# A second accumulator bank for one scan group, and the last token tile combined by TensorE

## What was changed

Group 6 accumulates in bank 1 and group 7 in bank 0; the first sum of group 7 now waits for group 5 to be taken, as the semaphore count says, and no longer for group 6; `finish_group` of group 6 stands one pair later in VectorE's list. The output tiles 4 to 7 lie in banks 2, 4, 5, 6, and the steps in which parts of `project_out` run are set anew. Tile 7 is combined on TensorE, like the others, with a semaphore for each of its 8 gathers: rows 0 to 5 stand ahead of the wait for group 7, rows 6 and 7 after the last parts of tiles 4 to 6. ScalarE makes 8 more diagonals; of the last four copies from PSUM VectorE has tiles 5 and 7, ScalarE 4 and 6.

```diff
@@ -162,7 +162,7 @@
         def dA_light(n):
 
             return ROW[n % 2][:] if n % NS else dA[:, 0]
-        OUT = [PS[i][:, 0:DM] for i in (4, 5, 6, 7, 1, 2, 4, 5)]
+        OUT = [PS[i][:, 0:DM] for i in (4, 5, 6, 7, 2, 4, 5, 6)]
 
 
         ld_x, ld_x1, ld_gate, ld_in, ld_par, ld_wx, ld_wdt, ld_wout = map(
@@ -196,6 +196,7 @@
             sem, "t_ok xc_ok gu_ok th_ok gt_ok hh_ok ye_ok yc_ok".split())
         tick = sem("tick")
         g_ld = [sem(f"g_ld{i}") for i in range(4)]
+        g_end = [sem(f"g_end{k}") for k in range(K)]
         z_ps, z_ok, c8_eq, c8_pr, c8_ok = map(sem, "z_ps z_ok c8_eq c8_pr c8_ok".split())
         dg_ok, cb_ok, cb_out, o_ps, fin, o_st = map(sem, "dg_ok cb_ok cb_out o_ps fin o_st".split())
 
@@ -219,8 +220,12 @@
         ZERO_DMAS = 16
 
         Z_BANK = [PS[i] for i in (0, 1, 2, 3, 1, 2, 4, 5)]
-        PROJ = {9: (4, 0), 11: (4, 1), 13: (5, 0), 15: (5, 1), 21: (6, 0), 23: (6, 1), 25: (7, 0), 26: (7, 1),
-                27: (4, 2), 28: (5, 2), 29: (6, 2), 30: (7, 2)}
+        PROJ = {9: (4, 0), 10: (4, 1), 20: (5, 0), 21: (5, 1), 24: (6, 0), 25: (6, 1), 26: (4, 2), 27: (5, 2),
+                28: (7, 0), 29: (7, 1), 30: (6, 2), 31: (7, 2)}
+
+        def acc_of(g):
+
+            return PS[1] if g == G2 else Y_ACC
         block = ctx.enter_context(nc.Block())
 
         def at(t, i):
@@ -306,10 +311,10 @@
                 sp.wait_ge(y_st[j], 16 * (PAIRS // 2 + 1) + 16)
             sp.dma_start(x_sb[:], x_t).then_inc(ld_res, 16)
             for t in range(NT):
-                if t < NT - 1:
-                    sp.wait_ge(cb_out, t + 1)
+                if t in (5, 7):
+                    sp.wait_ge(fin, t // 2 - 1)
                 else:
-                    sp.wait_ge(fin, K + 1)
+                    sp.wait_ge(cb_out, t + 1 if t < 5 else NT - 2)
                 sp.dma_start(out_t[:, t], x_sb[:, t]).then_inc(o_st, 16)
             sp.wait_ge(o_st, 16 * NT)
 
@@ -389,7 +394,7 @@
                 for k in range(K):
                     pool.indirect_dma_start(
                         rows[t % 4][:, k, :], None, slot_y,
-                        bass.IndirectOffsetOnAxis(ap=slot_r[:, t * K + k:t * K + k + 1], axis=0)).then_inc(g_ld[t % 4], 16)
+                        bass.IndirectOffsetOnAxis(ap=slot_r[:, t * K + k:t * K + k + 1], axis=0)).then_inc(g_ld[t % 4] if t < NT - 1 else g_end[k], 16)
 
         @block.vector
         def _(dve):
@@ -606,10 +611,10 @@
                 nc.vector.tensor_tensor(ring[n % len(ring)] if ring else hc[:, j], H[:], bc[:, bass.ds(n, 1), 1].rearrange("p a l -> p (a l)"),
                                         ALU.mult).then_inc(hc_ok, 1)
 
-            def finish_group(g):
+            def finish_group(g, bank=None):
 
                 dve.wait_ge(acc_ok, (g + 1) * NS + C)
-                nc.vector.scalar_tensor_tensor(at(u_g, g), at(u_g, g), at(d_col, g), Y_ACC[:], ALU.mult, ALU.add).then_inc(y_out, 1)
+                nc.vector.scalar_tensor_tensor(at(u_g, g), at(u_g, g), at(d_col, g), (bank or Y_ACC)[:], ALU.mult, ALU.add).then_inc(y_out, 1)
                 dve.wait_ge(y_out, g + 2)
                 nc.vector.tensor_tensor(at(u_g, g), at(u_g, g), at(z_sb, g), ALU.mult).then_inc(yz_ok, 1)
 
@@ -712,23 +717,16 @@
             pair0(G2, QG - 1, NS, hc_end, (G3,))
             pair0(G3, 0, 2 * NS, hc_end)
             pair0(G3, 1, 2 * NS, hc_end)
-            finish_group(G2)
-            for q in range(2, QG - 1):
+            pair0(G3, 2, 2 * NS, hc_end)
+            finish_group(G2, acc_of(G2))
+            for q in range(3, QG - 1):
                 pair0(G3, q, 2 * NS, hc_end)
             pair0(G3, QG - 1, 2 * NS, hc_end, ())
             finish_group(G3)
 
-            t = NT - 1
-            dve.wait_ge(ld_res, 16)
-            dve.wait_ge(g_ld[t % 4], (t // 4 + 1) * 16 * K)
-            for k in range(K):
-                if k:
-                    dve.wait_ge(fin, k)
-                nc.vector.scalar_tensor_tensor(x_sb[:, t], rows[t % 4][:, k], c8[:, t, k:k + 1], x_sb[:, t],
-                                               ALU.mult, ALU.add).then_inc(fin, 1)
-            dve.wait_ge(fin, K)
-            dve.wait_ge(o_ps, 4)
-            nc.vector.tensor_tensor(x_sb[:, t], x_sb[:, t], OUT[t], ALU.add).then_inc(fin, 1)
+            for t in (5, 7):
+                dve.wait_ge(o_ps, t - 3)
+                nc.vector.tensor_copy(x_sb[:, t], OUT[t]).then_inc(fin, 1)
 
         @block.scalar
         def _(act):
@@ -876,7 +874,7 @@
             def output(t):
                 nc.scalar.copy(x_sb[:, t], OUT[t]).then_inc(cb_out, 1)
 
-            for t in range(NT - 1):
+            for t in range(NT):
                 for i in range(4):
                     s = 4 * (t + 2) + i + 2
                     if s < 2 * NS:
@@ -888,7 +886,7 @@
                         if t > 1:
                             act.wait_ge(cb_ok, (t - 2) * K + k + 1)
                         nc.scalar.activation(diag[:, t % 3 * K + k], ident[:], ACT.Copy, scale=c8[:, t, k:k + 1]).then_inc(dg_ok, 1)
-            for t in range(4, NT - 1):
+            for t in (4, 6):
                 act.wait_ge(o_ps, t - 3)
                 output(t)
 
@@ -999,9 +997,11 @@
             def sum_states(g, n, ring, count):
 
                 pe.wait_ge(hc_ok, g * NS + n + C + 1)
-                if n == 0:
-                    pe.wait_ge(y_out, g + 1)
-                mm = nc.tensor.matmul(Y_ACC[:], ident[:], ring[n % len(ring)], start=(n == 0), stop=True, skip_group_check=True)
+                if n == 0 and g == G2:
+                    pe.wait_ge(scan_ok, G2 * NS + C)
+                elif n == 0:
+                    pe.wait_ge(y_out, min(g + 1, G2 + 1))
+                mm = nc.tensor.matmul(acc_of(g)[:], ident[:], ring[n % len(ring)], start=(n == 0), stop=True, skip_group_check=True)
                 if count:
                     mm.then_inc(acc_ok, count)
 
@@ -1107,8 +1107,11 @@
             def combine(t, ks):
                 if ks[0] == 0:
                     nc.tensor.matmul(OUT[t], ident[:], x_sb[:, t], start=False, stop=False)
-                    pe.wait_ge(g_ld[t % 4], (t // 4 + 1) * 16 * K)
+                    if t < NT - 1:
+                        pe.wait_ge(g_ld[t % 4], (t // 4 + 1) * 16 * K)
                 for k in ks:
+                    if t == NT - 1:
+                        pe.wait_ge(g_end[k], 16)
                     pe.wait_ge(dg_ok, t * K + k + 1)
                     nc.tensor.matmul(OUT[t], diag[:, t % 3 * K + k], rows[t % 4][:, k], start=False,
                                      stop=(k == K - 1 and t < 4)).then_inc(cb_ok, 1)
@@ -1139,16 +1142,16 @@
                 if s in PROJ:
                     t, k = PROJ[s]
                     pe.wait_ge(yz_ok, DT + k + 1)
-                    if k == 0:
-                        if t >= 6:
-                            pe.wait_ge(cb_out, t - 5)
-                        else:
-                            pe.wait_ge(row_ok[t - 4], NS + 1)
+                    if k == 0 and t >= 5:
+                        pe.wait_ge(cb_out, t - 4)
                     project_out(t, k)
             combine(NT - 2, range(K))
+            combine(NT - 1, range(K - 2))
             pe.wait_ge(yz_ok, G)
-            for t in range(4, NT):
+            for t in range(4, NT - 1):
                 project_out(t, DT - 1).then_inc(o_ps, 1)
+            combine(NT - 1, range(K - 2, K))
+            project_out(NT - 1, DT - 1).then_inc(o_ps, 1)
 
 
 def kernel(**inputs):
```

## The program it belongs to

```python
def reference(x, ...):
    xn = layernorm(x)
    return x + mamba(xn) + moe(xn)

def mamba(h):                      # d_inner 512, d_state 16, dt_rank 128
    x, z = split(h @ in_proj.T)
    x = silu(causal_conv4(x) + conv_b)
    dt, B, C = split(x @ x_proj.T)
    dt = softplus(dt @ dt_proj.T + 2 * dt_b)
    state = scan(exp(dt * A), dt * B * x)          # along the 512 positions
    y = (sum over the 16 states of state * C) + D * x
    return (y * z) @ out_proj.T

def moe(h):                        # 64 experts, 8 for each token, inner 128
    c = weights of the 8 most probable experts of each token
    return sum over experts e of c[e] * (silu(h @ w1[e].T) * (h @ w3[e].T)) @ w2[e].T
```

## Where the time went without the edit

| what | value |
|---|---|
| time, median of 3 runs (lowest to highest) | 493.65 us (493.43 to 495.03) |
| time of the profiled execution | 494.09 us |
| its span in the profile | 492.3 us |
| busy: TensorE matmul, VectorE, ScalarE, GpSimd | 407.2, 432.3, 248.1, 325.3 us |
| mean granted TensorE clock | 0.899 of full speed |
| granted clock from 439.3 to 448.1, to 454.2, to 489.6 us | 0.75, 0.52, 1.00 |
| TensorE busy in these three stretches | 0.05 of 8.80, 6.05 of 6.10, 35.37 of 35.40 us |
| VectorE: 8 steps that combine tile 7 (line 727) | 4.12 us, from 484.53 us |
| last gather issued by GpSimd, all 32 into this buffer alike | starts 478.88 us, median 2.8 us to landing |

### Profiler output for the unedited kernel

One profiled execution on the slowest core, in us unless ns is written; L12 is line 12 of the kernel. 1 busy time (PEld: TensorE's weight loads), 2 busy tenths in 40 slices (PEclk: granted clock), 3 DMA queues, 4 the chain that ended last, 5 costly groups with the idle time before them and its releaser, 6 DMA issues. The chain is left out here.

```text
span 492.3 us, 8730 instructions
## 1 busy us (share of the span) xinstructions
PE 407.2 (83%) x2094; PEld 296.4 (60%) x2094; DVE 432.3 (88%) x651; ACT 248.1 (50%) x469; POOL 325.3 (66%) x281
## 2 busy tenths in 40 slices
PE   1986988028849999899999998899989949865997
PEld 1632333002229788788888886788978735533675
DVE  5479999989986998999899997999899999999984
ACT  1345378032425556566566665565656522454560
POOL 2000578777776788878866655788878677778770
PEclk9787999655559999999999998999999988995999
DMA  8999399952235999999999996999999663333341
GB/s 277 428 425 425 138 331 400 407 221 102 107 138 173 346 359 380 366 321 351 387 339 346 343 352 225 352 325 366 353 357 351 229 202 95 101 110 107 114 117 53
DMA packets 51849, 134.39 MB, mean 273 GB/s; under 512 B 7120, under 2 KB 11216, under 8 KB 49776
## 3 DMA queue, kind: packets, MB, share of 16 engines
q1 hardware_dynamic: 45680, 117.31, 65.4%
q0 software_dynamic: 6144, 16.79, 10.5%
HBM read 90.49 MB, written 45.68 MB: 277 GB/s over the span
## 5 line engine op out<-in xcount | busy, mean ns | idle before, releaser
L344 POOL TENSOR_TENSOR dbu<-dtu,bc 128x512 f32 x80 | 102.9, 1288 | 57.5 <-DVE bank L600 47.1
L336 POOL DMA_INDIRECT slot_x<-x_sb,slot x64 | 67.6, 1056 | 69.3 <-DMA slot_x<-bc 50.1
L600 DVE TENSOR_TENSOR_SCAN bank<-dA,dbu 128x512 f32<-128x512 f32 x68 | 92.6, 1362 | 9.0 <-POOL dbu L344 1.5
L786 ACT ACTIVATE dA<-dt_sb,a_neg 128x512 f32<-128x512 f32 (+1 forms) x68 | 49.3, 726 | 69.2 <-DVE bank L600 66.4
L600 DVE TENSOR_TENSOR_SCAN bank<-bank,dbu 128x512 f32<-128x512 f32 x60 | 73.7, 1229 | 5.3
L1034 PE MATMUL bank<-x_sb,wring 128*128 128x128 f32 x528 | 67.5, 283 | 0.0
L606 DVE TENSOR_TENSOR hc<-bank,bc 128x512 f32<-128x512 f32 x90 | 61.8, 686 | 5.0 <-POOL hp L354 3.3
L1034 PEld LDWEIGHTS bank<-x_sb,wring 128*128 128x128 f32 x528 | 64.8, 200 | 0.5 <-issue 0.5
L1034 PE MATMUL bank<-x_sb,xw 128*128 128x128 f32 x512 | 62.6, 275 | 0.2 <-DMA xw<-w_moe 0.2
L786 ACT ACTIVATE bank<-dt_sb,a_neg 128x512 f32 x60 | 41.6, 693 | 37.7 <-DVE bank L600 37.3
L1034 PEld LDWEIGHTS bank<-x_sb,xw 128*128 128x128 f32 x512 | 59.7, 192 | 0.6 <-issue 0.6
(11 more groups left out here) (175 smaller groups left out, 731.2 us busy)
## 6 DMA issues: line engine op xcount, KB each, us to landing
xw<-w_moe SPq DMA_DIRECT2D x64, 384.0 KB, 5.2
wring<-w_moe SPq DMA_DIRECT2D x64, 384.0 KB, 5.2
slot_y<-x_sb SPq DMA_DIRECT2D x66, 256.0 KB, 5.4
slot_x<-bc SPq DMA_DIRECT2D x16, 1024.0 KB, 21.7
bc<-bc_dram SPq DMA_DIRECT2D x8, 1024.0 KB, 16.2
xg<-slot_x SPq DMA_DIRECT2D x16, 512.0 KB, 5.9
xw<-slot_x SPq DMA_DIRECT2D x16, 512.0 KB, 5.9
slot_y<-w_moe SPq DMA_DIRECT2D x1, 2048.0 KB, 14.8
```

What stands on the lines that cost most here:

```text
L336: pool.indirect_dma_start(slot_x, bass.IndirectOffsetOnAxis(ap=slot[:, t * K + k:t * K + k + 1], axis=0), x_sb[:, t, :], None).then_inc(sc ...
L344: nc.gpsimd.tensor_tensor(dbu[:, j], at(dtu, g), bc[:, bass.ds(n, 1), 0].rearrange("p a l -> p (a l)"), ALU.mult).then_inc(dbu_ok, 1)
L600: nc.vector.tensor_tensor_scan(H[:], dA[:, j] if fall is None else fall, dbu[:, j], 0.0, ALU.mult, ALU.add).then_inc(scan_ok, 1)
L786: nc.scalar.activation(dA[:, j] if fall is None else fall, at(dt_sb, g), ACT.Exp, scale=a_neg[:, bass.ds(g, 1), bass.ds(n, 1)].rearrange(" ...
```

## Forecast, written ahead of the run

The prediction took TensorE's queue to bound the end: 3.9 us for tile 7 plus 0.4 us for a projection, less 3.5 us of removed lag, 0.8 us more than before, giving 494.4 us, range 493.0 to 495.8 us.

## Timing with the edit

The edit cost 0.59% of the run time.

| | device time, median of 14 executions (lowest to highest) | ratio to before, 95% interval |
|---|---|---|
| before | 494.85 us (492.03 to 497.13) | |
| changed | 497.96 us (495.81 to 500.97) | 1.0059 (1.0037 to 1.0081) |

The medians are 3.1 us apart, so the change makes the kernel slower; the ratio gives 2.9 us, interval 1.8 to 4.0 us. The tails are therefore compared by their distance from VectorE's last product with C, not by their place in the span.

A forecast was written before the change was run, and what follows sets the result against it.

The forecast's parts named there:

- a moved projection: TensorE's tail: one projection (tile 7, k = 2) moves behind the last sum, adding 0.43 us.
- Who sets the end: Last stretch: VectorE's scans, 2.55 us apart, set the pace; TensorE's queue, never waiting from its last sum, bounds the end.
- What the second bank gives: Group 7's sums: TensorE's 8.80 us idle time goes, so the last sum starts at about 478.6 us, gaining 3.5 us.
- What tile 7 costs: TensorE's tail: eight rows and residual are nine matmuls of 0.43 us, 3.9 us; VectorE's replaced steps give nothing back.
- Their sum: TensorE's end: 3.9 + 0.4 - 3.5 = 0.8 us more, near 490.2 instead of 489.4 us.
- The clock: Steps 11 to 19: a fallen clock would leave TensorE late again, adding up to 2 us; slower by over 0.3%: chance 0.22.
- The final copy and store follow as before.: After TensorE's end: the last copy and store were to follow unchanged, with no time added.

## Afterwards

### Why the prediction was wrong

The main cause of the slowdown (3.1 us between the medians) has two parts, of about the same size. The work of tile 7 that TensorE now does behind the last sum, 3.9 us and a moved projection of 0.4 us, is 1.0 us more than the time the second bank gives back. And TensorE's longer list of instructions brings one more 16 KB fetch of instructions, which in the changed kernel falls beside or behind the last stores and costs 0.7 to 1.0 us in the two executions where it was traced. With that fetch moved to 13 us before the end, by 32 idle semaphore increments at the head of TensorE's list and nothing else, the ratio to the kernel before went from 1.0059 and 1.0052, its two measurements, to 1.0012 (0.9989 to 1.0036). From VectorE's last product with C to the end of the execution the changed kernel took 17.5 and 17.1 us, against 15.5 us before: 1.9 and 1.6 us more. The remaining 1 us or so of the 3.1 us shows in neither tail.

- Where the forecast stood. It named 494.4 us, 0.8 us above a median of three executions of the kernel before, 493.65 us. Beside the changed kernel, 14 executions of the kernel before had a median of 494.85 us. So 1.2 us of the miss of 3.6 us (497.96 - 494.4) is the starting value, and 2.3 us is the change itself, 3.1 us instead of 0.8 us.
- Who sets the end. The prediction said that VectorE sets the pace of the scan steps and TensorE's queue the end. That held: VectorE's scans started 2.5 us apart before and after, and TensorE worked without a gap from the last sum to the end.
- What the second bank gives. The forecast was 3.5 us, since TensorE had stood idle for 8.8 us and was 3.5 us behind at the last sum. The last sum did start 3.3 us sooner against its product, 0.2 us behind it, where the forecast had put nothing between them. With the second bank and the new places of the projections alone TensorE ended 2.9 us sooner and the kernel was 2.1 us faster (0.9957, 0.9944 to 0.9970). The other 0.4 us went to the projection that now stands behind the last sum.
- What tile 7 costs. The forecast was 3.9 us, with nothing given back by VectorE, whose steps for tile 7 had ended before TensorE. With tile 7 moved alone TensorE ended 3.7 us later and the kernel was 3.4 us slower (1.0068, 1.0035 to 1.0101).
- Their sum. The forecast was 0.8 us more at TensorE's end; both traces of the changed kernel show 1.0 us. This part of the forecast was right but for the 0.2 us before the last sum, and the kernel with the fetch moved agrees with it: 1.0012, 0.6 us, interval -0.5 to 1.8 us. The forecast also gave the end of TensorE before as 489.4 us; its own rows give 489.6 us (487.85 + 1.74), and the 0.8 us rests on the terms 3.9 + 0.4 - 3.5 and not on that difference.
- The clock. A fall of TensorE's clock in the steps without a projection was named as a danger. The granted clock there was 1.00, with TensorE busy for 7.10 of 8.80 us (81%, where the forecast had about 70%).
- The step that failed: "The final copy and store follow as before." The copy did, in 0.42 us. In the first trace of the changed kernel the last store took 2.8 instead of 1.8 us, with a 16 KB instruction packet just ahead of it; in the second the store took its usual time, the same packet came 1.8 us after the span had ended, and the device time was 2.46 us longer than the span instead of about 1.8 us. Of 21 executions of the changed kernel 15 took 2.5 to 3.0 us more than their span, of 50 of the kernel before none over 2.1 us. The sum had counted what TensorE executes and not how long its list had become.

The Trainium skill, "Runtime: NRT & Kernel Launch", section "Instruction fetch mechanics", says that an engine's instructions come in blocks of 16 KiB, 256 instructions each, which its sequencer fetches over a DMA queue while it executes, and that this is "mostly hidden". The packets on q8 agree (12 packets, 0.20 MB), and so does the one more packet that 52 instructions added to TensorE's list brought; those of the other instruction queue, q14, are half as large (14 packets, 0.11 MB), and there the measurement decides. No cost of the extra fetch was seen in the three traces where it fell 7 us or more before the end; at the end its cost was not hidden.

What stays open: only 0.7 to 1.0 us of the fetch's cost is seen directly, as the late end of the execution or as the late store, while moving it gained about 2 us. The intervals of the ratios are 1 us or more wide to either side, so the other 1 us may be spread between executions. A spread of that size was measured elsewhere: with 24 idle increments in ScalarE's list the kernel before took 0.9 us more (1.0019, 0.9991 to 1.0047), though from the last product to the end of the execution its trace shows 15.1 us, 0.4 us less than before. The idle increments in TensorE's list also shift all its earlier fetches. That this makes a kernel faster by itself is not borne out: in the kernel before, 52 of them changed nothing that could be measured (1.0008, 0.9981 to 1.0035). Why the fetch comes before the last store in some executions and after it in others was not found.

### What to carry to other kernels

Work moved off one engine is only a gain if that engine ended last: here 4.1 us of VectorE's time hid behind TensorE; in its place came 3.9 us on TensorE that nothing hid. Price the two halves of a change by themselves; the second bank alone was worth 2.1 us and was lost in the pair. When a long unrolled list grows, count the packets of the instruction queues before and after, and compare device time with span, since a packet behind the span is not counted on the page: one that falls beside or behind the last stores costs time that no engine's row shows, and a few idle instructions at the head of the list can move it away.

### What the runs showed of the hardware

- An instruction fetch can hold up data. The extra 16 KB packet took 1.0 us, to 495.18 us, and the store beside it was complete at 494.9 us but for one engine's share, whose eight packets came from 495.16 to 495.88 us.
- A fetch that comes after the last store has landed goes with a later end of the execution, although the span in the profile ends before it: the traced one by 0.7 us, and 15 of 21 executions of the changed kernel by 0.7 to 1.2 us. The difference between device time and span is worth reading: it was 1.72 to 2.08 us in all 50 executions of the kernel before.
- The place of the fetch differs between executions of one program (494.2 us in one, 495.8 us in another), though VectorE's last product came 1.7 us earlier in the second. In both it came after TensorE's last matmul had ended (493.1 and 491.4 us), so no matmul was waiting for it.
- In this program q8 moves with TensorE's list: with 32 increments added to the changed kernel's, its last two packets came at 439.8 and 478.8 us instead of 453.8 and 494.2 us. With 24 added to ScalarE's list of the kernel before, the last packet of q14 moved, to 446.9 from 461.2 us.
